# The channels of one image spread over the spare lanes of three others in an attention and FFT-filter block

## The diff under test

The 96 channels of image 0 (`SPREAD`) are cut into 3 parts of 16 a side. Part n goes to the 16 spare lanes of each side of image n + 1. From the filtered spectrum to the gate there are then three groups of 128 lanes (`GROUPS`), named by images 1, 2 and 3.

- `filter.0.h` stays on PE and DVE, but its three products write 4 strips x 2 sides x 3 groups x 16 columns (`filtered`, `mixed`, `per_strip`). POOL's zeroing of those columns goes.
- `edge.0`, `back.0`, `rows.0`, `cols.0`, `rdiff.0`, `cdiff.0`, `gelu.0` and `gate.0` go. Those of the other images work on 128 lanes, with the convolution's taps in a table of their own for each group, and wait for image 0's filter too.
- The second matrix product of image 0 takes its gates from three places. Those of groups 1 and 2 are moved by SP with four DMAs from `GT` to lanes 96 to 127 of image 0's input `X`, and `base.0.h` contracts over all 128 lanes with `ATS` (AT copied by POOL's new step `spread.0`, and 32 rows of `w_out` loaded by DMA). Those of group 3 come through `final.0`, over 64 lanes a side, with zeros for the channels of image 3.
- `final.0` comes last on PE, ACT and SP; image 0's bank is `CH`, that of the others `CV`.
- All four orders are laid anew. `LATE` is loaded in two parts, the second with `w_out`, later; SP's wait ahead of the images is for the last load on ACT's queue (`spread_in`) in place of `back_in`.

```diff
-LANES = GELU_AT + GATED
+LANES = 2 * GELU_AT
+PART = GELU_AT - GATED
+SPREAD = 0
+GROUPS = B - 1
...
 PE_ORDER = steps("""
-    gram.0 spec.0.0 gram.1 stats.0 gram.2 stats.1 spec.1.0 stats.2 shift.0 gram.3 project.0 shift.1
-    stats.3 shift.2 logits.0 project.1 spec.1.1 project.2 shift.3 softmax.0 logits.1 logits.2 project.3
-    spec.2.0 attend.0 softmax.1 setup.0 mix.0 softmax.2 logits.3 second.0 attend.1 spec.3.1 mix.1 group.0
-    spec.0.1 attend.2 second.1 softmax.3 spec.2.1 mix.2 group.1 fold.0 spec.3.0 filter.0.0 second.2
-    fold.1 attend.3 filter.0.1 mix.3 edge.0.0 group.2 second.3 back.0.0 filter.1.0 fold.2 group.3
-    edge.0.1 filter.1.1 back.0.1 edge.1.0 back.1.0 fold.3 edge.1.1 filter.2.0 base.0.0 back.1.1 base.0.1
-    edge.2.0 filter.2.1 back.2.0 final.0 edge.2.1 filter.3.0 back.2.1 filter.3.1 edge.3.0 base.1.0
-    back.3.0 base.1.1 edge.3.1 back.3.1 final.1 base.3.0 base.2.0 base.2.1 final.2 base.3.1 final.3
+    gram.0 spec.0.0 gram.1 stats.0 gram.2 stats.1 gram.3 shift.0 stats.2 shift.1 stats.3 project.0
+    spec.3.0 project.1 logits.0 shift.2 shift.3 logits.1 project.2 softmax.0 spec.1.0 project.3 logits.2
+    softmax.1 spec.2.1 attend.0 logits.3 softmax.2 mix.0 setup.0 attend.1 second.0 softmax.3 mix.1
+    spec.3.1 group.0 second.1 attend.2 spec.0.1 mix.2 spec.2.0 fold.0 group.1 attend.3 second.2
+    filter.0.0 mix.3 group.2 spec.1.1 fold.1 second.3 filter.0.1 fold.2 filter.1.0 filter.2.0 filter.1.1
+    group.3 filter.2.1 back.1.0 edge.1.0 back.2.0 fold.3 edge.1.1 back.1.1 edge.2.0 filter.3.0 base.1.0
+    back.2.1 edge.2.1 base.1.1 filter.3.1 final.1 edge.3.0 back.3.0 edge.3.1 base.2.0 back.3.1 base.2.1
+    final.2 base.0.0 base.3.0 base.3.1 base.0.1 final.3 final.0
...
 ACT_ORDER = steps("""
-    spec.0.0 shift.0 tk.0 spec.1.0 shift.1 shift.2 tk.1 kl.0 tk.2 shift.3 softmax.0 spec.1.1 kl.1 tk.3
-    kl.2 q1.0 softmax.1 spec.2.0 aas.0 q1.1 softmax.2 spec.3.1 kl.3 spec.0.1 aas.1 q1.2 weigh.0 spec.2.1
-    fold.0 softmax.3 weigh.1 q1.3 aas.2 fold.1 spec.3.0 aas.3 weigh.2 edge.0.0 edge.0.1 weigh.3 edge.1.0
-    fold.2 gelu.0.0 fold.3 edge.1.1 gelu.0.1 edge.2.0 edge.2.1 gelu.1.0 final.0.0 gelu.1.1 final.0.1
-    edge.3.0 gelu.2.0 edge.3.1 gelu.2.1 final.1.0 final.1.1 gelu.3.0 gelu.3.1 final.2.0 final.2.1
-    final.3.0 final.3.1
+    spec.0.0 shift.0 shift.1 tk.0 tk.1 shift.2 kl.0 shift.3 tk.2 spec.3.0 softmax.0 kl.1 tk.3 kl.2 q1.0
+    softmax.1 spec.1.0 spec.2.1 kl.3 q1.1 aas.0 softmax.2 spec.3.1 q1.2 aas.1 softmax.3 weigh.0 spec.0.1
+    fold.0 aas.2 q1.3 spec.2.0 weigh.1 spec.1.1 aas.3 weigh.2 fold.1 fold.2 edge.1.0 weigh.3 edge.1.1
+    fold.3 edge.2.0 gelu.1.0 gelu.1.1 edge.2.1 edge.3.0 final.1.0 final.1.1 gelu.2.0 gelu.2.1 edge.3.1
+    final.2.0 final.2.1 gelu.3.0 gelu.3.1 final.3.0 final.3.1 final.0.0 final.0.1
...
 DVE_ORDER = steps("""
-    gram.0 var.0 gram.1 norm.0 gram.2 var.1 var.2 norm.1 norm.2 gram.3 project.0 var.3 logits.0 norm.3
-    project.1 rq.0 project.2 softmax.0 logits.1 logits.2 attend.0 rq.1 softmax.1 project.3 mix.0 attend.1
-    rq.2 logits.3 softmax.2 second.0 setup.0 attend.2 mix.1 group.0 second.1 rq.3 softmax.3 group.1 mix.2
-    attend.3 filter.0.0 second.2 mix.3 filter.0.1 group.2 second.3 filter.1.0 group.3 filter.1.1 rows.0
-    cols.0 gate.0.0 filter.2.0 gate.0.1 filter.2.1 rows.1 cols.1 filter.3.0 gate.1.0 gate.1.1 rows.2
-    filter.3.1 cols.2 gate.2.0 gate.2.1 cols.3 rows.3 gate.3.0 gate.3.1
+    gram.0 gram.1 var.0 var.1 norm.0 gram.2 norm.1 gram.3 var.2 var.3 project.0 norm.2 norm.3 logits.0
+    project.1 logits.1 rq.0 softmax.0 project.2 attend.0 logits.2 rq.1 project.3 softmax.1 logits.3 rq.2
+    attend.1 mix.0 softmax.2 setup.0 second.0 mix.1 attend.2 rq.3 group.0 softmax.3 second.1 mix.2
+    attend.3 group.1 second.2 mix.3 group.2 filter.0.0 filter.0.1 second.3 filter.1.0 filter.2.0
+    filter.1.1 group.3 filter.2.1 cols.1 rows.1 filter.3.0 gate.1.0 gate.1.1 cols.2 filter.3.1 rows.2
+    gate.2.0 gate.2.1 rows.3 cols.3 gate.3.0 gate.3.1
 """)
 POOL_ORDER = steps("""
-    var.0 var.1 var.2 var.3 logits.0 logits.1 logits.2 logits.3 group.0 group.1 group.2 rdiff.0 group.3
-    cdiff.0 rdiff.1 cdiff.1 rdiff.2 cdiff.2 cdiff.3 rdiff.3
+    var.0 var.1 var.2 var.3 logits.0 logits.1 logits.2 logits.3 group.0 group.1 spread.0 group.2 group.3
+    cdiff.1 rdiff.1 cdiff.2 rdiff.2 rdiff.3 cdiff.3
...
+FINAL_STEPS = [s for s in ACT_ORDER if s[0] == "final"]
+PROJECTED = [s for s in PE_ORDER if s[0] == "final"]
+SP_ORDER = [s for b in range(1, B) for s in [("move", b, 0), ("move", b, 1)] * (b < GROUPS) + [f for f in FINAL_STEPS if f[1] == b]] + [
+    f for f in FINAL_STEPS if f[1] == SPREAD]
...
-        X = sb("X", [C, B, PIX])
+        X = sb("X", [128, B, PIX])
         XT = sb("XT", [STRIP, B, 2 * STRIPS, C1])
         XF = sb("XF", [C1, B, PIX])
-        ZA = sb("ZA", [STRIP, B, 2 * STRIPS, 2 * GELU_AT])
-        ZP = sb("ZP", [STRIP, B, 2 * STRIPS, 2 * GELU_AT])
-        ZQ = sb("ZQ", [STRIP, B, 2 * STRIPS, 2 * GELU_AT])
-        RR = sb("RR", [LANES, B, 2 * BLOCKS + 2, W])
-        CC = sb("CC", [LANES, B, 2 * (BLOCKS * SPAN + HALO)])
-        RD = sb("RD", [LANES, B, 2 * BLOCKS, W])
-        CD = sb("CD", [LANES, B, 2, BLOCKS, HALO, STRIPS])
-        GE = sb("GE", [GATED, B, PIX])
-        GT = sb("GT", [LANES, B, HALF])
+        ZA = sb("ZA", [STRIP, GROUPS, 2 * STRIPS, LANES])
+        ZP = sb("ZP", [STRIP, GROUPS, 2 * STRIPS, LANES])
+        ZQ = sb("ZQ", [STRIP, GROUPS, 2 * STRIPS, LANES])
+        RR = sb("RR", [LANES, GROUPS, 2 * BLOCKS + 2, W])
+        CC = sb("CC", [LANES, GROUPS, 2 * (BLOCKS * SPAN + HALO)])
+        RD = sb("RD", [LANES, GROUPS, 2 * BLOCKS, W])
+        CD = sb("CD", [LANES, GROUPS, 2, BLOCKS, HALO, STRIPS])
+        GE = sb("GE", [GELU_AT, GROUPS, PIX])
+        GT = sb("GT", [LANES, GROUPS, HALF])
...
-            return PAIR[b % 2][0:LANES].rearrange("c h q -> c (h q)")
+            return PAIR[(b - 1) % 2][:].rearrange("c h q -> c (h q)")
...
         def filtered(tile, b, h):
-            return tile[:, b, STRIPS * h:STRIPS * (h + 1), :].rearrange(
-                "p s (g z) -> p s g z", g=2)[:, :, :, 0:GATED]
-
-        def per_strip(tile):
+            of = tile[:, :, STRIPS * h:STRIPS * (h + 1), :].rearrange("p n s (g z) -> p n s g z", g=2)
+            if b == SPREAD:
+                return of[:, :, :, :, GATED:GELU_AT].rearrange("p n s g j -> p s g n j")
+            return of[:, b - 1, :, :, 0:GATED]
+
+        def mixed(step):
+            of = filter_bank(step)[:, 0:STRIPS * C]
+            if step[1] == SPREAD:
+                return of.rearrange("p (s g n j) -> p s g n j", s=STRIPS, g=2, j=PART)
+            return of.rearrange("p (s g c) -> p s g c", s=STRIPS, g=2)
+
+        def per_strip(tile, b):
+            if b == SPREAD:
+                return tile[:].rearrange("p (g n j) -> p g n j", g=2, j=PART).unsqueeze(1).broadcast_to(
+                    [2 * FREQ, STRIPS, 2, GROUPS, PART])
             return tile[:].rearrange("p (g c) -> p g c", g=2).unsqueeze(1).broadcast_to([2 * FREQ, STRIPS, 2, GATED])
...
-            sp.wait_ge(back_in, 16)
+            sp.wait_ge(spread_in, 16)
             for b in range(B):
-                sp.dma_start(X[:, b, :], x[b]).then_inc(x_in[b], 16)
-            for step in ACT_ORDER:
-                if step[0] == "final":
-                    _, b, h = step
-                    sp.wait_ge(f_free, 2 * b + h + 1)
+                sp.dma_start(X[0:C, b, :], x[b]).then_inc(x_in[b], 16)
+            for step in SP_ORDER:
+                if step[0] == "move":
+                    b, h = step[1:]
+                    sp.wait_ge(gate_set, through(GATE_STEPS, ("gate", b, h)))
+                    sp.dma_start(X[C + PART * (b - 1):C + PART * b, SPREAD, HALF * h:HALF * (h + 1)],
+                                 GT[GELU_AT * h + GATED:GELU_AT * (h + 1), b - 1, :]).then_inc(moved[h], 16)
+                else:
+                    b, h = step[1:]
+                    sp.wait_ge(f_free, through(FINAL_STEPS, ("final", b, h)))
                     sp.dma_start(out[b][:, HALF * h:HALF * (h + 1)],
-                                 X[:, b, HALF * h:HALF * (h + 1)]).then_inc(stored, 16)
+                                 X[0:C, b, HALF * h:HALF * (h + 1)]).then_inc(stored, 16)
...
-            nc.gpsimd.memset(ZA[:, :, :, GATED:GELU_AT].rearrange("p b s z -> p (b s) z"), 0.0).then_inc(pool_set, 1)
-            nc.gpsimd.memset(ZP[:, :, :, GATED:GELU_AT].rearrange("p b s z -> p (b s) z"), 0.0).then_inc(pool_set, 1)
-            nc.gpsimd.memset(ZQ[:, :, :, GATED:GELU_AT].rearrange("p b s z -> p (b s) z"), 0.0).then_inc(pool_set, 1)
...
+                elif step[0] == "spread":
+                    pool.wait_ge(at_set, b + 1)
+                    ins = nc.gpsimd.tensor_copy(ATS[0:C, :], AT[0:C, b, :])
...
-            act.dma_start(LATE[:], late).then_inc(late_in, 16)
+            act.dma_start(LATE[:, 0:L_OUT], late[:, 0:L_OUT]).then_inc(late_in, 16)
```

(56 more changed lines are left out.)

68 lines of the change are left out of this document (40 added, 28 removed).

## The computation

```python
x = x + L0(gn(x))   # channel attention: 8 heads of 12 channels
x = x + L1(gn(x))   # filter block

def L0(x):          # per image
    q, k, v = split(einsum(x, qkv_w))
    attn = softmax(l2norm(q) @ l2norm(k).T * temperature)   # 12x12 for each head
    return proj_w @ (attn @ v) + proj_b

def L1(x):
    t = einsum(x, w_in)                     # 96 -> 96
    tf = rfft2(t in 8x8 patches) * fft_filter
    t = irfft2(tf)
    t = depthwise 3x3 convolution(t, w_dw)  # over patch borders, zero padding
    x1, x2 = t[:48], t[48:]
    return w_out @ (gelu(x1) * x2)          # 48 -> 96
```

## Baseline

| what | value |
|---|---|
| three runs | 77.47, 77.68, 79.47 us (median 77.68) |
| the profiled execution's own time | 77.52 us |
| its span, first to last instruction | 75.5 us |
| busy PE, DVE, ACT, POOL | 68.6, 45.7, 29.9, 17.2 us |
| mean granted clock of PE | 0.987 |
| moved by DMA | 5.87 MB |

### Its profile

One profiled execution on the slowest core, in us unless ns is written; L12 is line 12 of the kernel. 1 busy time (PEld: TensorE's weight loads), 2 busy tenths in 40 slices (PEclk: granted clock), 3 DMA queues, 4 the chain that ended last, 5 costly groups with the idle time before them and its releaser, 6 DMA issues.

```text
span 75.5 us, 1565 instructions
## 1 busy us (share of the span) xinstructions
PE 68.6 (91%) x536; PEld 57.0 (76%) x536; DVE 45.7 (61%) x172; ACT 29.9 (40%) x83; POOL 17.2 (23%) x36
## 2 busy tenths in 40 slices
PE   4997995999999999999999999999999999999800
PEld 4796992959799999999999977796899779232100
DVE  0002137575537968696598869139899994986300
ACT  0037000265485676432323862020267208337560
POOL 2075072506070322002064007000070001600000
PEclk9999999999999999999999999999999999999995
DMA  0899933997000000000000000000003300042354
GB/s 7 278 307 354 319 130 78 313 263 189 0 4 0 0 0 9 0 0 0 4 9 0 0 0 0 0 0 0 9 0 104 104 4 0 0 142 66 99 173 146
DMA packets 3191, 5.87 MB, mean 78 GB/s; under 512 B 528, under 2 KB 1648, under 8 KB 3184
## 3 DMA queue, kind: packets, MB, share of 16 engines
q1 hardware_dynamic: 2064, 4.74, 20.9%
q10 hardware_dynamic: 1120, 1.04, 4.9%
HBM read 4.21 MB, written 1.57 MB: 77 GB/s over the span
## 4 chain that ended last, share of the span: by engine, by line
PE 45%; DVE 24%; issue 9%; POOL 6%; DMA 4%; ACT 3%; ACTq 2%; DVEq 1%; POOLq 0%
PE CH L678 13%; PE CV L678 12%; PE AB L678 12%; PE VB L678 8%; DVE VB L666 4%; DVE AB L649 4%; DVE AB L666 4%; DVE VB L649 4%; DMA CST<-in_consts 4%; DVE ZP L634 2%; DVE ZQ L635 2%; DVE GT L672 2%; ACT GE L528 2%; ACTq L259 2%; POOL CD L447 1%
## 5 line engine op out<-in xcount | busy, mean ns | idle before, releaser
L678 PEld LDWEIGHTS CH<-CST,ZA 128*112 128x112 f32 x64 | 7.1, 178 | 1.8 <-issue 1.8
L678 PE MATMUL AB<-CST,XT 128*97 128x128 f32 x64 | 8.4, 275 | 0.0
L678 PE MATMUL CH<-CST,ZA 128*112 128x80 f32 x64 | 7.6, 261 | 0.0
L678 PEld LDWEIGHTS AB<-CST,XT 128*97 128x97 f32 x64 | 7.4, 164 | 0.0
L480 ACT ACTIVATE RR<-CH 112x128 f32<-112x128 f32 x8 | 2.2, 276 | 10.8 <-PE CH L678 10.7
L443 POOL TENSOR_TENSOR RD<-RR 112x256 f32<-112x256 f32 x4 | 2.9, 726 | 15.5 <-ACT CC L483 15.4
L678 PE MATMUL CV<-X,AT 96*96 96x512 f32 x12 | 6.1, 601 | 0.2 <-ACT BT L520 0.2
L678 PE MATMUL VB<-CST,ZP 128*112 128x128 f32 x32 | 6.2, 274 | 0.0
L678 PE MATMUL AB<-CST,ZP 128*112 128x128 f32 x32 | 6.1, 274 | 0.0
L678 PE MATMUL VB<-CST,ZQ 128*112 128x128 f32 x32 | 6.1, 272 | 0.0
L678 PE MATMUL AB<-CST,ZQ 128*112 128x128 f32 x32 | 6.1, 272 | 0.0
(11 more groups left out here) (155 smaller groups left out, 145.8 us busy)
## 6 DMA issues: line engine op xcount, KB each, us to landing
X<-in_x SPq DMA_DIRECT2D x4, 384.0 KB, 5.1
out<-X SPq DMA_DIRECT2D x8, 192.0 KB, 2.1
XT<-in_xT SPq DMA_DIRECT2D x3, 388.0 KB, 6.9
XT<-in_xT SPq DMA_DIRECT2D x2, 194.0 KB, 3.1
CST<-in_consts ACTq DMA_DIRECT2D x1, 232.0 KB, 7.7
WTS<-in_weights ACTq DMA_DIRECT2D x1, 168.0 KB, 7.2
LATE<-in_late ACTq DMA_DIRECT2D x1, 148.5 KB, 7.7
CST<-in_consts ACTq DMA_DIRECT2D x1, 128.0 KB, 7.1
```

Of the source, the lines that this page charges most:

```text
L678: return nc.tensor.matmul(o, lhsT, rhs, start=start, stop=stop)
```

## On the chip

Faster: a run takes 6.4% less time than it did.

The changed kernel takes 72.92 us (median of 4 executions, 72.45 to 73.69), the kernel before 77.63 beside it. The ratio is 0.9358, with a 95% interval of 0.9313 to 0.9403: 6.4% faster, 4.7 us off the medians. The prediction was 71.6, 1.3 us too low, in a range of 70.5 to 73.7.

A forecast was written before the change was run, and what follows sets the result against it. PE, busy 91%, was taken as the bound. `final.3` at 70.47 - 5.2 - 1.03 - 0.94 = 63.3, plus a 6.3 tail, gives span 69.6; with 2.02 above span, 71.6 us, range 70.5 to 73.7 (8 in 10).

The forecast's parts named there:

- The price list and the sum: PE step durations read from the old trace and added up; dropping image 0's `edge` and `back` halves saves 5.2 us.
- The lanes at nothing: Taps, gates, GELUs and matmuls of the other images on 128 lanes in place of 112: no added time.
- The wait of 0.94: PE's wait at 12.67 us for image 2's diagonal, taken as filled by `gram.3` in the new order: 0.94 us gained.
- The mark of taps: Start of the first tap, behind the added `filter` halves, `back.2.0` and `fold.3`: from 40.44 to 43.2 us.
- The spread products at 0.47 each: Image 0's six DVE products in runs of 16 cost what they did before; 2.8 us more in all at the other end.
- the tie behind them: PE and DVE arrive together within 0.5 us at the point where the taps begin, leaving no slack.
- The moves: SBUF-to-SBUF DMAs of gates into image 0's input land in about 2.1 us, hidden ahead of `base.0.0`; 5.0 us if loaded.
- Rival 3: Gate DMAs land late: at 5 us `base.0.0` is 2.1 late, time 73.7 us; chance 0.07.
- rivals 1 and 4: 1: DVE binds before the taps, 73.0 us, chance 0.17; 4: short-run products make it slower than before, 79.6, chance 0.03.
- rival 2: The laid-out order stalls in several small places, PE gaining nothing at 12.67 and losing 0.5 to 1: 73.2 us; chance 0.19.
- The front: Start of the kernel up to `gram.1`: two more DMA issues on ACT counted as covered, `gram.1` starting as before.
- The tail: From `final.3` to span end, with four ACT evacuations: 6.3 us against 5.0, 1.3 more.

## Looking back

### Why the prediction was right

- *The price list and the sum.* Adding up PE's steps gave 55.9 us from gram.1 to `final.3`, measured 56.4. In the new order PE is bound by its own work (72% of the chain, 0.33 us idle in 56.4), and there a sum of steps holds. The premise that the old order was bound the same way was too simple: 1.76 us of PE taken out there gave 0.4 by the ratio and 0.8 in the trace, 3.3 us of DVE gave nothing. The change takes 5.2 us of `edge` and `back` from PE, moves 1.0 of `final.0` behind `final.3`, fills about 1.0 of waits and gives back 0.8 for the lanes, 6.4 by these; measured 6.7. It is likely that the removed work comes through in full only by the new order, and not shown: no run has the old order with image 0 spread. Some luck is in the 0.5: with the 0.8 for the lanes the sum would have been 56.7, so the other terms erred by 0.3 the other way.
- *The lanes at nothing*: wrong for PE, by 0.8 us. It held on DVE and ACT, whose durations did not change (a tap behind `cols` takes 352 ns on 128 lanes and 348 on 112); the reason that I gave looked at them alone. The edge's price of 0.83 was also taken at a place where it was high; behind `back.0.1` it is 0.76 before the change (40.24 to 41.00), and 0.75 with 112 lanes.
- *The wait of 0.94*: right in kind, as a part of the new order; undone it cost between 0.45 and 1.1 us. It is not gone in every execution: in two of eight traces with this order 0.55 and 0.63 us of it came back.
- *The mark of taps*: 43.2 forecast, 44.46 measured (44.95 in the first trace, just short of the 45 that was to show a wrong forecast); 0.8 of it is the later gram.1, 0.3 the lanes.
- *The spread products at 0.47 each*: right; the tie behind them nearly, since 2.8 us more of them made PE wait 2.0.
- *The moves*: right (1.9 us, hidden). The 2.0 us and the size that the prediction takes from the Trainium skill ("DMA: Bandwidth & Descriptors", anatomy of one DMA) are stated there for DMAs that GpSimd issues; these go through SP, and the 1.9 us are near it all the same. Rival 3's price was too low: I priced the delay and not the clock. At a delay of 3.9 us it is already slower than before, where the prediction still had 76.6 for one of 5.0.
- *The other rivals*: rivals 1 and 4 fall by the products at 0.55 us each, image 0's too, and rival 2 by PE's 0.33 us of idle time from gram.1 to `final.3`.
- *The front*: the sum left gram.1 where it was. It came 0.8 to 1.4 us later, and by the marks this is half of the miss. With an earlier gram.1 PE would have been held at `shift.0` in some executions, so it may be less. The cause is open: the two loads that the prediction called covered cost nothing in the old kernel, and moved away in the changed one they gave 0.65 us, not clear of the noise.
- *The tail*: 6.3 forecast, 6.5 measured; the landing of the last store is 0.3 longer.

### What to carry to other kernels

Where work is packed into idle lanes, count it at nothing on the engines whose durations the lanes left alone here (DVE and ACT), but on the matrix engine as wider weights: with moving data as narrow as 80 columns the pace went by the columns of the weights, with 128 columns hardly. A full engine is not yet the bound: take a part of its work out alone, and where less comes off the time than was taken out, look for the waits that have grown, and lay the order anew around them. And price a long wait on the matrix engine at more than its length: here 3.9 us of waiting cost 1.3 more by the clock.

### What was not expected of the hardware

After 3.86 us of waiting PE ran at a granted clock of about 0.5 for the next 3.4 us (0.52 from 63.7 to 66, and 0.89 as the mean from 67 to 68, where it came back). After stretches with 1.55 and 1.21 us busy of 2.00 it did so for some 7 us. The moves from SBUF to SBUF, 32 KB each, landed in 1.9 us, the stores to memory in 2.1 before the change, and of the last four stores, issued within 2.04 us, the slowest in 3.5.
